# Differential attention: projecting values first, loading them during the query and key jobs

## What was changed

The jobs now run in the order values, queries, keys. The ScalarE queue loads both halves of the values after job 0, then both halves of the queries after job 1, then the first tile of keys. The SyncE queue doubles the values between the stores of job 2 and loads key tiles 1 and 2 there; tile 3 and the second round follow in the attention's block.

```diff
--- before.py
+++ after.py
@@ -2416,6 +2416,10 @@
         for slot in range(4):
             engine.wait_ge(self.stored[slot], 16 * (2 * job + r + 1))
 
+    def tile_stored(self, engine, job, t):
+
+        engine.wait_ge(self.stored[t % 4], 16 * (2 * job + t // 4 + 1))
+
     def load_lambdas(self, sp):
         for i, vec in enumerate(self.lams):
             sp.dma_start(self.lam_in[:, i, :], rows_of(vec, P)).then_inc(self.lam_loaded, 16)
@@ -2431,10 +2435,10 @@
         for s in range(8):
             engine.dma_start(self.K[QD * s:QD * s + QD, s % 4, 16 * e:16 * e + 16, :], src[r, e, s]).then_inc(self.k_loaded[e], 16)
 
-    def load_values(self, engine, r):
+    def load_values(self, engine, r, parts=(0, 1, 2, 3)):
         xs = slice(r * TOKENS // 8, (r + 1) * TOKENS // 8)
         src = self.v.rearrange("(x s) (h d) -> s h x d", s=4, h=VH)
-        for s in range(4):
+        for s in parts:
             engine.dma_start(self.V[2 * VH * s:2 * VH * s + VH, xs, :], src[s][:, xs, :]).then_inc(self.v_first[r], 16)
 
     def spare(self):
@@ -2493,7 +2497,7 @@
         lam_summed, lam_exp_ready, chain = s.sem("lam_summed"), s.sem("lam_exp_ready"), s.sem("chain")
         norm = TileNorm(nc, ctx, "con", x_sb, ident, a_hi, a_lo, y, [(0, 4), (4, TILES)], gamma=gamma_row[:], beta=beta_row[:], kept=c,
                         affine=(affine_loaded, 32))
-        drams = (ins.q, ins.k, ins.v)
+        drams = (ins.v, ins.q, ins.k)
 
         def cols(t):
             return slice(t * P, (t + 1) * P)
@@ -2526,6 +2530,17 @@
                 for n in range(TILES, JOBS * TILES):
                     wait_kept(sp, n)
                     sp.dma_start(drams[n // TILES][cols(n % TILES), :], out[:, n % OUT, :]).then_inc(ins.stored[n % OUT], 16)
+                    if n == 2 * TILES:
+                        ins.double_values(sp, 0)
+                    if n == 2 * TILES + 2:
+                        ins.double_values(sp, 1)
+                    if n == 2 * TILES + 3:
+                        ins.tile_stored(sp, 2, 1)
+                        sp.wait_ge(ins.k_cleared, 1)
+                        ins.load_keys(sp, 0, 1)
+                    if n == 2 * TILES + 5:
+                        ins.tile_stored(sp, 2, 2)
+                        ins.load_keys(sp, 0, 2)
 
             @block.gpsimd
             def _(pool):
@@ -2575,16 +2590,19 @@
                         high_w(1)
                 act.wait_ge(lam_summed, 1)
                 nc.scalar.activation(lam_exp[:], lam_sum[:], ACT.Exp).then_inc(lam_exp_ready, 1)
+                ins.half_stored(act, 0, 0)
+                ins.load_values(act, 0, (0, 1))
                 high_w(2)
+                ins.load_values(act, 0, (2, 3))
+                ins.half_stored(act, 0, 1)
+                act.wait_ge(c_ready, TILES)
+                ins.load_values(act, 1)
                 for r in range(2):
-                    ins.half_stored(act, 0, r)
+                    ins.half_stored(act, 1, r)
                     ins.load_queries(act, r)
-                ins.half_stored(act, 1, 0)
+                ins.tile_stored(act, 2, 0)
                 act.wait_ge(ins.k_cleared, 1)
-                for e in range(QUARTERS):
-                    ins.load_keys(act, 0, e)
-                ins.half_stored(act, 2, 0)
-                ins.load_values(act, 0)
+                ins.load_keys(act, 0, 0)
 
             @block.vector
             def _(dve):
@@ -2793,16 +2811,12 @@
 
             @block.sync
             def _(sp):
-                ins.double_values(sp, 0)
-                ins.half_stored(sp, 1, 1)
+                ins.tile_stored(sp, 2, 3)
+                ins.load_keys(sp, 0, 3)
                 ins.half_stored(sp, 2, 1)
-                sp.wait_ge(scored, 1)
-                ins.load_keys(sp, 1, 0)
-                ins.load_values(sp, 1)
-                for e in range(1, QUARTERS):
+                for e in range(QUARTERS):
                     sp.wait_ge(scored, e + 1)
                     ins.load_keys(sp, 1, e)
-                ins.double_values(sp, 1)
                 with nc.allow_non_contiguous_dma(reason="2048 values, once"):
                     sp.dma_start(b1_sb[:], b1.rearrange("(c p) -> p c", p=P)).then_inc(b1_loaded, 16)
                 sp.wait_ge(scored, WORK)
@@ -3318,7 +3332,7 @@
     with ExitStack() as mid:
         ins = DiffInputs(nc, mid, (lq1, lk1, lq2, lk2), qoT, keys)
         cross_out_stage(nc, x_sb, c, qoT, wo_hi, wo_lo, cross_bo, g1, be1,
-                        (Wq, Wk, Wv), (QD**-0.5, 1.0, 1.0), (bo, b2), ins, ident)
+                        (Wv, Wq, Wk), (1.0, QD**-0.5, 1.0), (bo, b2), ins, ident)
         differential_stage(nc, ins, ident, x_sb, c, Wo, g2, be2, W1, b1, W2, ternary, norm)
     return ternary, norm
```

## The program it belongs to

```python
q = (x @ Wq.T).reshape(b, n, H, D, 2).transpose(0, 1, 4, 2, 3).reshape(b, n, 2 * H, D) * scale
k = (x @ Wk.T).reshape(b, n, H, D, 2).transpose(0, 1, 4, 2, 3).reshape(b, n, 2 * H, D)
v = (x @ Wv.T).reshape(b, n, H, 2 * D).transpose(0, 2, 1, 3)
att = jnp.einsum('bnqd,bnkd->bnqk', q, k)
...
att = jax.nn.softmax(att.astype(jnp.float32), axis=-1)
lam = jnp.exp(jnp.sum(lq1 * lk1)) - jnp.exp(jnp.sum(lq2 * lk2)) + LAMBDA_INIT
att6 = att.reshape(b, n, 2, H, 2, H)
att2 = att6[:, :, 0, :, 0, :] - lam * att6[:, :, 1, :, 1, :]
out = jnp.einsum('bnah,bhnd->bnad', att2, v)
```

## Where the time went without the edit

| | |
|---|---|
| median of 3 runs | 3107.2 us (3105.85 to 3109.8) |
| the profiled execution | 3109.19 us, span 3107.4 us |
| TensorE matmul busy | 2913.5 us (94%) |
| VectorE busy | 1612.5 us (52%) |
| ScalarE busy | 1191.8 us (38%) |
| mean granted TensorE clock | 0.969 |
| busy shares, 2600 to 2610 us (last of the key job, PE 10.00 us of 10) | VectorE 2.77 us |
| busy shares, 2640 to 2660 us (attention, PE 7.16 us of 20) | VectorE 19.42 us |

### Profiler output for the unedited kernel

How to read it: one execution, slowest core, us unless ns; L and a number is a source line. 1 busy time by engine, 2 the same in 40 slices (tenths; PEclk the granted TensorE clock), 3 DMA queues, 4 the chain that set the end, 5 groups by cost and what they waited for, 6 DMA issues and landing times. The chain is left out here.

```text
span 3107.4 us, 55478 instructions
## 1 busy us (share of the span) xinstructions
PE 2913.5 (94%) x23641; PEld 2312.9 (74%) x23644; DVE 1612.5 (52%) x3377; ACT 1191.8 (38%) x1885; POOL 84.0 (3%) x67
## 2 busy tenths in 40 slices
PE   6998997999989999999999999999999978689987
PEld 3444776788877888888888888888888867567864
DVE  4333523544454555555554555555555464764487
ACT  2212222333233444344433444334443331635675
POOL 0000101000000000000000000000000013010000
PEclk9999998999999999999999999999999989689988
DMA  7987010111211111101110111101111017705300
GB/s 262 319 288 255 1 44 25 41 41 61 81 51 49 46 47 33 32 28 47 46 33 25 36 47 46 33 23 38 46 41 41 29 45 149 77 31 166 115 15 28
DMA packets 174040, 222.36 MB, mean 72 GB/s; under 512 B 56416, under 2 KB 109664, under 8 KB 173424
## 3 DMA queue, kind: packets, MB, share of 16 engines
q1 hardware_dynamic: 146064, 198.01, 21.1%
q10 hardware_dynamic: 27744, 20.98, 3.0%
HBM read 206.36 MB, written 10.49 MB: 70 GB/s over the span
## 5 line engine op out<-in xcount | busy, mean ns | idle before, releaser
L91 PE MATMUL xa_J<-xa_c_hi,xa_wk_hi 128*128 128x402 f32 x1024 | 364.5, 356 | 4.3 <-ACT xa_kT L1944 3.0
L2056 DVE CUSTOM_DVE_ANT_0 xa_pr<-xa_S,xa_m 128x402 f32<-128x402 f32 x512 | 271.0, 572 | 166.0 <-PE xa_S L2205 166.0
L92 PE MATMUL xa_J<-xa_c_lo,xa_wk_hi 128*128 128x402 f32 x1024 | 354.1, 346 | 0.0
L93 PE MATMUL xa_J<-xa_c_hi,xa_wk_lo 128*128 128x402 f32 x1024 | 354.1, 346 | 0.0
L91 PE MATMUL xa_J<-xa_wv_hi,xa_c_hi 128*128 128x512 f32 (+1 forms) x832 | 335.3, 403 | 0.0
L93 PE MATMUL xa_J<-xa_wv_hi,xa_c_lo 128*128 128x512 f32 (+1 forms) x832 | 327.3, 393 | 0.0
L92 PE MATMUL xa_J<-xa_wv_lo,xa_c_hi 128*128 128x512 f32 (+1 forms) x832 | 327.3, 393 | 0.0
L1944 ACT ACTIVATE xa_kT<-xa_J,cl_bk 128x402 f32<-128x402 f32 x256 | 151.7, 593 | 457.5 <-PE xa_J L93 457.5
L2083 DVE TENSOR_TENSOR cl_v<-xa_J,cl_bv 128x512 f32<-128x512 f32 (+1 forms) x208 | 143.5, 690 | 262.0 <-PE xa_J L93 224.3
L1960 ACT ACTIVATE xa_pr<-xa_pr,xa_nm 128x1608 f32<-128x1608 f32 x128 | 208.6, 1632 | 95.0 <-DVE xa_nm L2072 95.0
L91 PEld LDWEIGHTS xa_J<-xa_c_hi,xa_wk_hi 128*128 128x128 f32 x1024 | 192.7, 188 | 66.3 <-ACT xa_kT L1944 42.9
(11 more groups left out here) (461 smaller groups left out, 5499.1 us busy)
## 6 DMA issues: line engine op xcount, KB each, us to landing
bl_rows<-in_ctx SPq DMA_DIRECT2D x40, 1024.0 KB, 8.3
main_x<-in_ctx_cols SPq DMA_DIRECT2D x192, 201.0 KB, 3.0
bl_cols<-in_ctx_cols SPq DMA_DIRECT2D x24, 1024.0 KB, 10.4
main_qoT<-in_L_ffn_w ACTq DMA_DIRECT2D x32, 512.0 KB, 3.8
main_x<-in_ctx_cols SPq DMA_DIRECT2D x64, 197.5 KB, 2.7
moe_raw<-in_L_ffn_routed_w SPq DMA_DIRECT2D x24, 512.0 KB, 4.1
main_qoT<-in_L_attn_W SPq DMA_DIRECT2D x16, 512.0 KB, 3.7
bl_early<-in_ctx SPq DMA_DIRECT2D x8, 768.0 KB, 12.6
```

Of the source, the lines that this page charges most:

```text
L91: pe.matmul(out, w_hi, x_hi, start=first, stop=False)
L92: pe.matmul(out, w_hi, x_lo, start=False, stop=False)
L93: return pe.matmul(out, w_lo, x_hi, start=False, stop=last)
L2056: nc.vector.tensor_tensor_reduce(out=pr[:, r, ks], in0=S[:, r, 0:KG], in1=m[:, ks], scale=1.0, scalar=NEVER, op0=ALU.add, op1=ALU.max, acc ...
```

## Expected

The VectorE was taken to set the attention's pace, starting late and waiting for scores. 7 us from closed gaps plus 3 us from an earlier block end made 10 us: 3107.2 - 10 = 3097 us, range 3087 to 3108 us.

## Measured

New time over old: 1.0053, so slower.

The changed kernel takes 3125.68 us (3119.51 to 3128.97) against 3107.2 us (3105.85 to 3113.37): ratio 1.0053, 95% interval 1.004 to 1.0065, that is 12 to 20 us slower. The forecast was 3097 us, faster.

The account below looks back on a forecast made before the run.

Parts of the forecast that it names:

- The block was to end 3 us earlier: End of the projections' block: 3 us later to 7 us earlier than before; 3 us earlier was counted.
- the ScalarE's tail should give back 7 us: Handover to the attention: 10.67 us of value-load issue leave the ScalarE's tail, which would give about 7 us.
- The second doubling was priced at its issue alone: SyncE queue after the values land: 5.6 us of issue, then two key tiles of 7.2 us at worst, then last stores.
- The SyncE was to wait for the values in the middle of the stores: Last projection job: the SyncE queue waits amid its stores for values landing near 2618 us, finishing about 2632, at worst 2638.
- The values were to be in SBUF by 2618 us: Value loads during the projections: 2 MB at 64 GB/s, some 32 us from 2586 us, land near 2618 us.
- The gaps in the attention close: VectorE's three waits for scores in the attention, 3.94, 2.87 and 2.83 us: most of 9.6 us should go, 7 counted.
- late second-round keys: First two VectorE gaps: key issue starts only at 2649.4 us behind the doubling, and the values' second half comes between.
- The projection products do not stall: Projections: matrix products should not stall, since four result banks and four output buffers give a store over ten microseconds.
- The other side: Values, queries and doubling share saturated DMA engines; first keys or queries some 18 us late, about 3115 us; slower: 0.12.

## Looking back

### Why the prediction was wrong

The main cause of the slower time: the doubling of the values, 2 MB copied within SBUF, was put into a stretch in which stores, values, queries and keys already kept the DMA engines full. (Without the doublings their busy share is 90% or more in every slice from 2613 to 2643 us.) It slows the other transfers there, and so holds the ScalarE, which cannot leave the projections' block until its key loads are issued: from its six value loads to the last key load it takes 65.9 us with the doublings in the stretch and 50.2 us with the doublings moved to the attention. That move alone took the kernel from 3125.7 to 3108.4 us. With the doublings left in the stretch but issued by GpSimd, so that no store stood behind them, it was 3124.8 us, and the ScalarE took 66.0 us; so the queue is not what mattered. In the changed kernel the SyncE left the block 1.7 us behind the ScalarE (2665.1 against 2663.3 us); with GpSimd issuing, it left at 2656.5 us, and the attention began as late, on the ScalarE alone.

The Trainium skill, "DMA: Bandwidth & Descriptors", section "Issuing engines are not separate DMA queues", says that transfers started by different engines end on the same 16 DMA engines and interleave. This case agrees: eight key loads took 20.75 us of issue with the doubling on the SyncE queue, 20.30 us with it on GpSimd's, 12.35 us without it.

Point by point, in two spans: the handover, from the start of the last projection product to the VectorE's first pass on the scores, and the attention, from there to the start of the last multiplication of its output.

- **The block was to end 3 us earlier, as the ScalarE's tail should give back 7 us.** This step failed, and it decides the sign: the handover grew by 26.1 us, from 11.1 to 37.2 us. The forecast took 10.67 us of value issue out of the end of the queue and assumed the rest would be short. In its place the queue issued values, queries and the first keys one behind another until 2663.3 us, 32 us after the last projection product started. Even without the doublings it was last, at 2645.2 us, and the handover was 20.4 us.
- **The second doubling was priced at its issue alone, 5.6 us on the SyncE, the first at nothing.** The size failed: taking both doublings out shortens the handover by 37.2 - 20.4 = 16.8 us. As an estimate, 2.1 MB at the 145 GB/s that the changed kernel's engines moved around the end of the projections is 14.5 us. The bytes show it too: from its six value loads to the end of the block the changed kernel moved 10.31 MB in 68.0 us, and with the doublings in the attention it moved 8.55 MB in 50.7 us. The forecast added up the issue of one queue at a time instead.
- **The SyncE was to wait for the values in the middle of the stores.** It did, for 11.8 us, until 2636.4 us in place of the 2618 us forecast, and the last tile's copy stood 26 us. As a cause it falls: with the waits kept (7.6 us there) and only the transfers moved to the attention, the kernel took 3107.5 us, as without the waits (3108.4 us).
- **The values were to be in SBUF by 2618 us, read at 64 GB/s.** That rate was read in the attention of the kernel before, where little but keys was loaded beside them; here they shared the engines with stores and the doubling, and the wait for them ended 18 us later than forecast. Their small pieces matter, but less than the doubling: read in contiguous runs (which puts them in the wrong places), six value loads went from 27.19 to 2.72 us of issue and the kernel from 3125.7 to 3117.9 us only.
- **The gaps in the attention close.** This held and was undersized: 7 us were counted, and the attention is 106.8 - 95.3 = 11.5 us shorter. The reason given for the first two gaps, late second-round keys, does not fit the trace before, and would not fit the third. The first and the third of the VectorE's gaps (3.94 and 2.83 us) come from pauses of the TensorE inside a group of 64 score products (10 ran before the 4.02 us pause and 54 after it, 22 before the 3.41 us pause and 42 after it; its timeline stands in the last section), and the wait for keys stands ahead of all 64. Before the second gap (2.87 us) the score products follow the TensorE's earlier work without a pause. Taking all value loads out of the attention was not needed either: with the second half of the values loaded and doubled in it, the attention took 94.7 us.
- **The projection products do not stall.** Held: from the first to the last they take 2626.6 - 2556.7 = 69.9 us before and 2631.1 - 2562.5 = 68.6 us after.
- **The other side was named.** The sentence on saturated engines and keys 18 us late is what happened, with 26 us in place of 18; any slower time had been given a chance of 0.12.

So the kernel gains 11.5 us in the attention and pays 26.1 us for it at the handover. With the doublings moved back into the attention, gain and price cancel, and the time is that of before (ratio 0.9996); half the values in the attention leaves at most 5 us of gain (ratio 0.9984 to 1.0003).

Left open: why the attention is shorter in the changed kernel and in all five variants of it. The TensorE's pauses of 3.4 to 4.0 us inside the score products are gone in all six (none is longer than 1.42 us), but no run isolates what made them.

### What to carry to other kernels

Before loads are pulled forward into a stretch, add up the bytes of all queues there, copies within SBUF included, and divide by a rate that the same kernel shows with a like mix of transfers: here it was 64 GB/s where value reads in 128-byte pieces ran nearly alone, and 145 to 172 GB/s for the mix around the end of the projections. If the sum is longer than the stretch, the loads land after its end, and a block that ends only when its last load is issued ends late with them. A wait seen at one engine (here 26 us for an output buffer) is no proof of the cause: with the wait kept and the transfer moved away, the time was that of the kernel before.

### What the runs showed of the hardware

Issuing a load is not a fixed cost. Eight key loads of 32 KB cost the ScalarE 11.96 and 12.35 us in the two variants without a doubling in the stretch, 17.10 us with one, and 20.30 to 26.08 us with both. The engines' busy share does not tell these apart: from 2613 to 2643 us it was 90% or more in every slice where the loads took 12.35 us, and less in several where they took 26.08 us. How the engines divide their time among the queues is not shown. An engine that only issues can thus be the last in a block.

TensorE paused in the middle of a run of products for which all waits had been passed. From its timeline in the kernel before:

```profile
2664.75 0.60 PE L2846 MATMUL df_S<-di_K,main_qoT 64*32 64x128 f32 x10
2669.36 1.92 PE L2846 MATMUL df_S<-di_K,main_qoT 64*32 64x128 f32 x54 [4.02 <-issue]
...
2696.06 0.63 PE L2846 MATMUL df_S<-di_K,main_qoT 64*32 64x128 f32 x22
2700.11 1.51 PE L2846 MATMUL df_S<-di_K,main_qoT 64*32 64x128 f32 x42 [3.41 <-issue]
```

The first pause falls where the DMA share (the time of all packets over that of 16 engines, above 1 where packets overlap) is 1.77 and 1.67 (2660 to 2670 us), the second where values are being doubled. In the attention of the changed kernel, where the share falls to 0.01, the pauses are 1.42 and 1.23 us. The Trainium skill, "Runtime: NRT & Kernel Launch", section "Instruction fetch mechanics", says that each engine streams its instructions in blocks of 16 KiB through a DMA queue of its own. The profile page of the kernel before has such a queue, 180 packets and 2.95 MB, about 16 KB each. That the pauses are blocks landing late behind data is only a guess: no run separates it, and two runs speak against it. With half the values loaded in the attention the share was 1.68 and the pauses were 1.15 us at most; with both doublings in it the share was 0.98 and no group of score products paused.
